# Layer 3 of a compressed interaction network: column tiles for the two blocks in place of the two halves of the fields

## The edit

The gram of a slot is laid out anew. Column tile k now holds block k, with all 24 fields and the plain sum (25 columns per row) in each tile, where before a column tile held a half of the fields (13 columns per row) and the blocks followed one another along the columns. The matmuls of `gram_of` become half as many and 100 instead of 52 columns wide. `gram` is now 25 by 128 numbers per partition instead of 13 by 256. `sum_group` has the two blocks on different partitions, so each matmul uses 64 rows: twice as many matmuls of the same width, in four tiles (block by even or odd field). W2 is loaded in full for both halves of the partitions. ScalarE takes six copies out after a group instead of three, and VectorE adds the sums of the odd fields to those of the even ones (`add_odd`), in the slot after.

```diff
 ONE = SHC * F
 KX = 3 * F
 FC = F // 2
-GF = FC + 1
+GF = F + 1
 HG, FG = 16, 8
 HGS, FGS = H // HG, F // FG
 STEPS = HGS * FGS
...
         own_part = sb("own_part", [ONE, 1])
         mix = sb("mix", [ONE, 3, ONE])
         w1 = sb("w1", [128, STEPS, H])
-        w2 = sb("w2", [128, FC, H])
+        w2 = sb("w2", [128, F, H])
         wt1a = sb("wt1a", [2 * H, T1])
         wt1b = sb("wt1b", [H + DENSE, T1])
         wt2 = sb("wt2", [128, T1 // 128, T2])
...
         x2t = sb("x2t", [128, G, 2, H])
         diag = sb("diag", [128, 2, CH, CB, 1 + F])
         sum1 = sb("sum1", [128, SLOTS * BB])
-        gram = sb("gram", [128, GF, GP * SB])
+        gram = sb("gram", [128, GF, GP * BB])
+        odd_sums = sb("odd_sums", [128, 2, GP * BB])
         z12 = sb("z12", [2 * H, B])
         z0d = sb("z0d", [H + DENSE, B])
         h1 = sb("h1", [128, T1 // 128, 512])
...
         x2_copied, x2t_ready, x2t_copied = sem("x2_copied"), sem("x2t_ready"), sem("x2t_copied")
         x0t_ready, diag_done = sem("x0t_ready"), sem("diag_done")
         gram_ready, gram_copied = sem("gram_ready"), sem("gram_copied")
-        out2_ready, z12_copied, z0_copied = sem("out2_ready"), sem("z12_copied"), sem("z0_copied")
+        out2_ready, out2_copied, z12_done, z0_copied = sem("out2_ready"), sem("out2_copied"), sem("z12_done"), sem("z0_copied")
         mm1_ready, h1_done = sem("mm1_ready"), sem("h1_done")
         mm2_ready, h2_done = sem("mm2_ready"), sem("h2_done")
         mm3_ready, y_done = sem("mm3_ready"), sem("y_done")
...
             sp.dma_start(w0b[:, :, :], x["w0_lower"].rearrange("(c p) o -> p c o", p=ONE)).then_inc(w0_in, 16)
             sp.dma_start(unlike[:, :], x["unlike"]).then_inc(w0_in, 16)
             sp.dma_start(w1[:, :, :], x["w1"].rearrange("(c p) o -> p c o", p=128)).then_inc(weights_in, 16)
-            for odd in range(2):
-                rows = x["w2"][odd * FC * H:(odd + 1) * FC * H, :].rearrange("(c h) o -> h c o", h=H)
-                sp.dma_start(w2[odd * H:(odd + 1) * H, :, :], rows).then_inc(weights_in, 16)
+            for k in range(2):
+                rows = x["w2"].rearrange("(f h) o -> h f o", h=H)
+                sp.dma_start(w2[k * H:(k + 1) * H, :, :], rows).then_inc(weights_in, 16)
             sp.dma_start(wt1a[:, :], x["wt1"][H:3 * H, :]).then_inc(weights_in, 16)
             sp.dma_start(wt1b[0:H, :], x["wt1"][0:H, :]).then_inc(weights_in, 16)
             sp.dma_start(wt1b[H:H + DENSE, :], x["wt1"][3 * H:3 * H + DENSE, :]).then_inc(weights_in, 16)
...
                 act.wait_ge(gram_ready, q + 1)
                 if q % GP == 0 and q > 0 and part == 0:
                     act.wait_ge(out2_ready, q // GP)
-                first = q % GP * SB
+                first = q % GP * BB
                 nc.scalar.activation(
-                    gram[:, :, first:first + SB].rearrange("p f (c r b) -> p r c b f", r=2, b=CB)[:, part],
-                    misc[part][:, 0:CH * CB * GF].rearrange("p (c b f) -> p c b f", b=CB, f=GF), copy,
+                    gram[:, :, first:first + BB].rearrange("p f (g r b) -> p r g b f", r=2, b=CB)[:, part],
+                    misc[part][:, 0:G * CB * GF].rearrange("p (g b f) -> p g b f", b=CB, f=GF), copy,
                 ).then_inc(gram_copied, 1)
 
             def copy_out2(g):
 
                 act.wait_ge(out2_ready, g + 1)
-                half = GP * SB // 2
-                for k in range(2):
-                    first = g * GP * SB + k * half
-                    nc.scalar.activation(z12[H:2 * H, first:first + half], misc[0][H * k:H * k + H, 0:half], copy)
-                nc.scalar.activation(z12[0:H, g * GP * SB:(g + 1) * GP * SB], gram[0:H, 0, :], copy).then_inc(z12_copied, 1)
+                if g >= 1:
+                    act.wait_ge(z12_done, g)
+                rows = z12[:, g * GP * SB:(g + 1) * GP * SB].rearrange("p (s k b) -> p k s b", k=2, b=BB)
+                for k in range(2):
+                    nc.scalar.activation(rows[H:2 * H, k], misc[k][0:H, 0:GP * BB].rearrange("p (s b) -> p s b", b=BB), copy)
+                    last = nc.scalar.activation(odd_sums[H:2 * H, k, :], misc[k][H:2 * H, 0:GP * BB], copy)
+                last.then_inc(out2_copied, 1)
+                for k in range(2):
+                    last = nc.scalar.activation(rows[0:H, k], gram[H * k:H * k + H, 0, :].rearrange("p (s b) -> p s b", b=BB), copy)
+                last.then_inc(out2_copied, 1)
 
             def copy_sum1(nb):
 
...
                 nc.vector.tensor_reduce(sum1[:, p * BB:(p + 1) * BB], x1[:, p % 2, :].rearrange("p (g d b) -> p g b d", d=D, b=CB),
                                         AX.X, ALU.add).then_inc(x1_summed, 1)
 
+            def add_odd(g):
+
+                dve.wait_ge(out2_copied, 2 * g + 2)
+                rows = z12[H:2 * H, g * GP * SB:(g + 1) * GP * SB].rearrange("p (s k b) -> p s k b", k=2, b=BB)
+                sums = odd_sums[H:2 * H, :, :].rearrange("p k (s b) -> p s k b", b=BB)
+                nc.vector.tensor_tensor(rows, rows, sums, ALU.add).then_inc(z12_done, 1)
+
             def slot(q):
                 t = tile_turned_in(q)
                 for s in range(STEPS):
                     product(q, s)
+                    if s == 3 and q > GP and q % GP == 1:
+                        add_odd(q // GP - 1)
                     if s == 3 and t is not None and t > 4:
                         split_lo(t)
                     if s == 7 and t is not None and t <= 4:
...
             sum_x1(0)
             for q in range(SLOTS):
                 slot(q)
+            add_odd(GROUPS - 1)
 
         @block.tensor
         def _(pe):
...
             def gram_of(q):
 
                 width = CB * GF
-                for c in range(CH):
+                for g in range(G):
                     for part in range(2):
                         rows = slice(64 * part, 64 * part + 64)
-                        for odd in range(2):
-                            m = nc.tensor.matmul(misc[part][H * odd:H * odd + H, c * width:(c + 1) * width], x2t[rows, c % G, c // G, :],
-                                                 diag[rows, q % 2, c, :, FC * odd:FC * odd + GF], start=True, stop=True)
+                        for k in range(2):
+                            m = nc.tensor.matmul(misc[part][H * k:H * k + H, g * width:(g + 1) * width], x2t[rows, g, k, :],
+                                                 diag[rows, q % 2, k * G + g, :, :], start=True, stop=True)
                 m.then_inc(gram_ready, 1)
 
             def sum_group(g):
 
-                half = GP * SB // 2
                 for c in range(FC):
                     for k in range(2):
-                        m = nc.tensor.matmul(misc[0][H * k:H * k + H, 0:half], w2[:, c, :],
-                                             gram[:, 1 + c, k * half:(k + 1) * half], start=c == 0, stop=c == FC - 1)
+                        rows = slice(H * k, H * k + H)
+                        for odd in range(2):
+                            f = 2 * c + odd
+                            m = nc.tensor.matmul(misc[k][H * odd:H * odd + H, 0:GP * BB], w2[rows, f, :], gram[rows, 1 + f, :],
+                                                 start=c == 0, stop=c == FC - 1)
                 m.then_inc(out2_ready, 1)
 
             def top1(nb, half, b):
...
                 if q >= 1:
                     if q >= 2:
                         pe.wait_ge(gram_copied, 2 * q - 2)
+                    if q >= GP + 1 and q % GP == 1:
+                        pe.wait_ge(out2_copied, 2 * (q // GP) - 1)
                     turn_x2(q - 1)
-                if q >= GP + 1 and q % GP == 1:
-                    pe.wait_ge(z12_copied, q // GP)
                 collect_x0t(q)
                 contract(q, 2)
                 contract(q, 3)
                 if plain:
                     layer1(p, 0)
                 if top_a:
-                    pe.wait_ge(z12_copied, 2 * nb + 2)
+                    pe.wait_ge(z12_done, 2 * nb + 2)
                     pe.wait_ge(z0_copied, nb + 1)
                     top1(nb, 0, n % 2)
                 if top_b:
...
             gram_of(LAST)
             pe.wait_ge(gram_copied, 2 * SLOTS)
             sum_group(GROUPS - 1)
-            pe.wait_ge(z12_copied, GROUPS)
+            pe.wait_ge(z12_done, GROUPS)
             pe.wait_ge(z0_copied, NB)
             pe.wait_ge(multiplied, STEPS * SLOTS)
             top1(NB - 1, 0, 0)
```

## What the kernel has to compute

```python
e = jnp.stack([tbl_0[ids[:, 0]], ..., tbl_23[ids[:, 23]]], axis=1)      # (2048, 24, 16)
Xk = e
for W in (W0, W1, W2):                                                   # (F * H_prev, 64)
    Wr = W.reshape(24, Xk.shape[1], 64)
    Xk = jnp.einsum('bfd,bhd,fho->bod', e, Xk, Wr)
    outs.append(Xk.sum(axis=2))                                          # (2048, 64)
z = jnp.concatenate(outs, axis=1)
h = jnp.concatenate([z, dense_ctx], axis=1)                              # (2048, 208)
h = jnp.maximum(h @ W_top1 + b_top1, 0.0)
h = jnp.maximum(h @ W_top2 + b_top2, 0.0)
y = h @ W_top3
```

## Baseline

| | before |
|---|---|
| time, median of 3 runs | 745.21 us (745.15 to 745.9) |
| profiled execution, its own time | 747.39 us |
| span of the profile | 745.6 us |
| TensorE busy | 683.3 us (92%) |
| VectorE busy | 494.3 us (66%) |
| ScalarE busy | 336.3 us (45%) |
| GpSimd busy | 363.9 us (49%) |
| mean granted TensorE clock | 0.978 of full speed |

### Its profile

The page is one execution under the profiler, slowest core; times in us unless marked ns, Lnnn a source line. Parts: engine busy times, 40 slices in busy tenths (PEclk is TensorE's granted clock), DMA queues, the critical chain, the costliest instruction groups (busy, mean ns, idle before and its releaser), DMA issues.

```text
span 745.6 us, 12958 instructions
## 1 busy us (share of the span) xinstructions
PE 683.3 (92%) x5297; PEld 281.7 (38%) x5297; DVE 494.3 (66%) x468; ACT 336.3 (45%) x598; POOL 363.9 (49%) x388
## 2 busy tenths in 40 slices
PE   1368798989999999999999999999999999999977
PEld 0112243334434443444344434344344343344342
DVE  4006487785788568487888568477887567578920
ACT  1051445455455464445454554536553644544332
POOL 6777777767777572725756472726665000000000
PEclk9986899999999999999999999999999999999999
DMA  7038264655666526356656536266566546256400
GB/s 128 6 53 175 29 131 100 125 115 116 122 124 121 115 40 131 74 117 117 121 118 120 118 62 131 50 117 119 119 119 119 113 81 127 32 106 121 102 2 0
DMA packets 56584, 73.42 MB, mean 98 GB/s; under 512 B 16741, under 2 KB 23533, under 8 KB 56509
## 3 DMA queue, kind: packets, MB, share of 16 engines
q1 hardware_dynamic: 44237, 69.42, 47.1%
q0 software_dynamic: 12288, 3.17, 3.2%
HBM read 5.43 MB, written 0.01 MB: 7 GB/s over the span
## 4 chain that ended last, share of the span: by engine, by line
PE 86%; ACT 4%; POOL 3%; DVE 3%; issue 2%; DMA 1%; SPq 1%; ACTq 0%; DVEq 0%
PE acc L544 44%; PE acc L534 11%; PE ring L520 5%; PE misc L569 5%; PE ring L596 4%; PE ring L527 3%; PE misc L578 3%; POOL emb L206 3%; PE misc L559 2%; DVE prod L436 2%; PE ring L587 2%; PE misc L511 2%; PE ring L588 2%; PE misc L551 1%; SPq L188 1%
## 5 line engine op out<-in xcount | busy, mean ns | idle before, releaser
L436 DVE TENSOR_TENSOR prod<-ring,x1w 128x1024 f32<-128x1024 f32 x384 | 443.0, 1216 | 160.0 <-PE ring L520 148.8
L206 POOL DMA_INDIRECT emb<-in_table,idx x384 | 363.7, 947 | 207.8 <-issue 113.8
L544 PE MATMUL acc<-prod,w 128*64 128x512 f32 x1536 | 370.9, 608 | 7.2 <-DVE prod L436 5.1
L243 ACT ACTIVATE squares<-ring 120x1024 f32<-120x1024 f32 x96 | 98.1, 1024 | 182.9 <-PE ring L527 182.9
L544 PEld LDWEIGHTS acc<-prod,w 128*64 128x64 f32 x1536 | 97.7, 137 | 193.2 <-issue 133.5
L534 PE MATMUL acc<-squares,w 120*64 120x512 f32 x384 | 100.5, 612 | 1.2 <-ACT squares L243 1.2
L286 ACT ACTIVATE gram<-misc 128x416 f32<-128x416 f32 x64 | 55.6, 928 | 15.0 <-PE misc L569 13.9
L234 ACT ACTIVATE x0p<-misc 48x256 fp32r<-48x256 f32 x128 | 48.5, 379 | 21.7 <-PE misc L511 20.5
L527 PE MATMUL ring<-x0p,pair_sums 48*120 48x512 f32 x192 | 40.8, 423 | 11.2 <-ACT x0p L234 6.6
L520 PE MATMUL ring<-x0p,wide 48*128 48x512 f32 x192 | 48.3, 500 | 0.0
L253 ACT ACTIVATE x<-acc 128x512 f32<-128x512 f32 x32 | 19.2, 599 | 63.9 <-PE acc L534 63.9
(11 more groups left out here) (55 smaller groups left out, 269.9 us busy)
## 6 DMA issues: line engine op xcount, KB each, us to landing
x1w<-x SPq DMA_DIRECT2D x256, 256.0 KB, 5.2
emb<-in_table,idx POOLq DMA_INDIRECT x384, 2.4
wt<-in_wt SPq DMA_DIRECT2D x1, 512.0 KB, 6.0
w<-in_w SPq DMA_DIRECT2D x1, 384.0 KB, 4.1
w<-in_w SPq DMA_DIRECT2D x2, 192.0 KB, 4.9
wt1a<-in_wt SPq DMA_DIRECT2D x1, 256.0 KB, 5.1
idx<-in_ids SPq DMA_DIRECT2D x1, 180.0 KB, 3.2
wt1b<-in_wt SPq DMA_DIRECT2D x1, 128.0 KB, 5.0
```

Of the source, the lines that this page charges most:

```text
L206: nc.gpsimd.indirect_dma_start(out=emb[:, t % 2, f, :], out_offset=None, in_=x["tables"][f], in_offset=bass.IndirectOffsetOnAxis(ap=idx[:, ...
L243: nc.scalar.activation(squares[:, c, :], ring[b][0:ONE].rearrange("p k c -> p (k c)"), ACT.Square)\
L436: nc.vector.tensor_tensor(prod[:, (STEPS * q + s) % NZ, :], ring[n % 2].rearrange("p k c -> p (k c)"), x1w[:, q % 2, h, :], ALU.mult).then ...
L544: m = nc.tensor.matmul(acc[q % 2][H * k:H * k + H, :], w1[:, h * FGS + f, :], z[:, k * BLK:(k + 1) * BLK], start=s == 0, stop=s == STEPS - 1)
```

## Measured

The kernel now needs 1.0% more time.

The changed kernel takes 753.11 us (median; 752.63 to 753.15) against 745.56 us (745.15 to 746.04) for the kernel before: a ratio of 1.010, 95% interval 1.0082 to 1.0117. It is 7.5 us slower, where 6 us less was forecast.

The account below looks back on a forecast made before the run. TensorE, busy nine tenths or more of nearly every slice, was taken to set the pace: 745.2 - 12 (gram) + 4 (group ends) + 1 (end) + 0.5 (unnamed) = 738.7 us; predicted 739 us, range 734.5 to 747.

Parts of the forecast that it names:

- the gram's term: Gram matmuls on TensorE: 32 instructions of 100 columns at 21.9 ns, 0.38 us less a slot, 12 us over 32 slots.
- the group ends: After group sums: six ScalarE copies make x2 0.7 us later, about 0.5 us exposed, at seven group ends: 4 us lost.
- the clock: TensorE's granted clock: the forecast's sum held no term for it.
- The end: At the very end: 0.7 us of copies and VectorE's addition, estimated at 0.4 us, lie open: 1 us lost.
- The rival named: Four-tile matmuls: 5.5 ns added to each; gram saves only 6.5 us, sums lose 5 us; 748.7 us; slower given 0.16.

## Looking back

### Why the prediction was wrong

The forecast was 739 us: 12 us won on the gram, 5.5 us lost elsewhere, nothing for the clock. Measured were 753.1 us. The main cause is what the change put behind the group sums (the product with W2 after every four slots): ScalarE's longer row of copies, which stands ahead of its copy of the x2 that TensorE needs next, and VectorE's addition ahead of the last top layer. With the copies of the odd sums and the addition left out, and all matmuls kept, the kernel took 742.6 us, 10.5 us less; with six copies and an addition put on the old kernel, whose matmuls were not touched, it took 751.4 us, 5.8 us more; and with only the two copies of the plain sums moved behind the copy of x2 the changed kernel took 745.2 us. Of these differences about half, by the traces, is time waited; most of the rest is TensorE's clock, and 1.1 us of the 10.5 an earlier start.

Three steps of the prediction failed: the gram's term (12 us, measured 7.1), the group ends (4 us, measured 6.4), and the clock, which the sum put at nothing and which cost 5.0 us.

- **The gram: right place, term too large.** It was held that about 17 ns per instruction is a floor which wider instructions hide, so that half as many matmuls of 100 columns take 0.70 us a slot by their columns alone, 0.38 us less, 12 us in all. They took 0.85 us, 26.6 ns each: 0.23 us less, 7.1 us over 31 slots. A rate of 0.21 ns per column (half of the 0.426 ns that the two-tile sums show) makes 0.68 us of 3200 columns; the old gram, at 3328 columns, had 0.37 us above its columns, and the new one still has 0.17 us. So the surplus was not hidden by wider instructions; nearly half of it stayed. The group sums, 2.78 us at 2.62 us of columns, show the same 0.16 us, and cost 1.3 us over eight. Where the surplus comes from stays open.
- **The group ends: right mechanism, more than twice the size at each.** ScalarE's extra time was reckoned at 0.7 us, of which 0.5 us exposed, seven times, counted as 4 us. The extra time was 0.9 us (1.79 for 0.89): the four copies of sums started 0.28 us apart, as reckoned, but the two of plain sums took 0.65 us where 0.55 was reckoned, and the three copies before had taken 0.89 us, not 0.97. And it was exposed nearly in full: TensorE waited 0.80 us where it had not waited, and 1.64 us where it had waited 0.73. The later end of the sums adds 0.2 us. A group end cost 1.2 us, five times, 6 us; the first and the last of the seven cost 0.1 and 0.3 us. That alone is more than the gram wins in four slots. Ordering the copies by the half of the partitions that they read took 0.24 us off each wait.
- **The clock: a term put at nothing without a reason.** The sum priced every wait at its own length, as if TensorE went on at the same pace behind it. Behind the wait at the end, grown from 1.08 to 2.35 us, the top layer's first eight instructions ran at a granted clock of 0.51 and took 6.86 us instead of 3.44; behind the one of 1.64 us after slot 24 eight products took 3.03 us instead of 1.77, and with the four instructions behind them 1.7 us went. All four executions of the changed kernel had a mean clock of 0.972 or 0.973, the 21 of the kernel before 0.978 to 0.986. That the longer waits brought the low stretches is likely but not shown: equal waits went without them, and with the last wait filled by two extra matmuls the top layer ran at full clock but the sums ahead of it ran wholly at half.
- **The end: nearly right.** Copies and addition were put at 1 us there; the time from ScalarE's first copy of the last sums to the top layer grew from 1.03 to 2.27 us. A further 0.5 us of the forecast's sum has no name in it.
- **The rival named** put the time at 748.7 us, by a surplus on every four-tile instruction, by which the gram would save only 6.5 us and the sums take 5 us longer. Its gram came out nearly (7.1 us); the sums became 1.3 us longer, so the surplus does not go by the instruction. It held the same small terms for the group ends and none for the clock: that it came nearer to the time is luck in part.

The spans add up: 0.8 us at the start (which the change need not have caused), 7.1 us won on the gram, 6.4 us lost at group ends, 1.7 us of clock in slot 24, and at the end 1.2 us of copies and addition and 3.3 us of clock, less 0.4 us of gram and sums, make 5.9 us; the two spans differ by 5.8 us.

### What to carry to other kernels

When one engine is busy 92% of the time, a change that shortens its work is worth only what the other engines' hand-overs leave: look at what each step adds to the queue between a result and the next instruction that the busy engine waits for, and price the additions before the saving. Put copies that nobody waits for yet (here the plain sums) behind those that somebody does: with that move alone the changed kernel took 745.2 us instead of 753.1, level with the one before. A wait of one to two microseconds on TensorE was in some executions followed by a stretch at half clock, up to 3.4 us more, so a forecast should leave room for it. Order copies of small tiles on ScalarE so that neighbours read the same partitions; here it took 0.24 us off each wait.

### What the runs showed of the hardware

- ScalarE overlapped neighbouring 64x128 copies only while they read the same half of the partitions. A 64x128 copy of 0.27 us was followed after 0.17 us by one that read the same half, and after 0.27 to 0.28 us by one that read the other, in the traces of all seven kernels, wherever such neighbours stand; the outputs cannot be the cause, as all of the four copies write partitions 64 to 127. The Trainium skill, in ScalarE: Activation LUTs, What ACT_TABLE_LOAD costs, says that back-to-back activations overlap by about 93 ns; the trace agrees where the half stays (0.27 less 0.17 us) and shows none where it changes.
- TensorE's granted clock was 0.50 or 1.00 in whole stretches, and what lies between, as 0.58 or 0.63, was a stretch with both. The Trainium skill, in TensorE: Matmul & The Clock Gate, What's actually happening, lists two states, 1.2 and 2.4 GHz; the trace agrees. The same idle time did not always bring the low one: of three waits of 1.64 us in one execution (slots 8, 16 and 24) only the last was followed by it, and in the kernel with the filled end, with waits of 1.65 us, those of slots 16 and 24 were; with the copies reordered a wait of 1.41 us was, after slot 16. Before the last top layer, waits of 1.08, 1.20 and 1.95 us were followed by full clock, waits of 2.11 and twice 2.35 us by a low stretch. And the last group's sums, behind waits of 1.63 to 1.69 us, had a low stretch in six of the seven traced executions, that of the kernel before among them. What decides in a given execution stays open.
- Four 64x64 tiles of TensorE do stream side by side: 96 instructions of 128 columns took 2.78 us, 29 ns each, against 54.6 ns for one in two tiles of 128 rows. For sums over 128 rows this gives nothing, since there are twice as many.
- Kernels whose start is the same differed there by up to 1.4 us (first turn of x2 at 92.07 to 93.44 us in five kernels, one execution each), so a difference of that size at the start need not be the change's.
